# A power on GpSimd for the inverse deviation, and both products for maxima directly behind the scores

### What does this kernel compute?

```python
def _layernorm(x, gamma, beta):
    mu = jnp.mean(x, axis=-1, keepdims=True)
    var = jnp.mean(jnp.square(x - mu), axis=-1, keepdims=True)
    return (x - mu) * jax.lax.rsqrt(var + LN_EPS) * gamma + beta
...
q_in = _layernorm(decoder_hidden, gamma, beta)
kv_in = _layernorm(encoder_output, gamma, beta)      # encoder_output: 32 x 1500 x 128
q = q_in @ Wqkv[:D_MODEL].T
k = kv_in @ Wqkv[D_MODEL:2 * D_MODEL].T
v = kv_in @ Wqkv[2 * D_MODEL:].T
...                                                  # 16 heads of 8, rotary embedding on q and k
scores = jnp.einsum('bhqd,bhkd->bhqk', q, k) * SCALE
scores = scores + _temporal_bias(L_q, L_kv)[None, None, :, :]
attn = jax.nn.softmax(scores, axis=-1)
attended = jnp.einsum('bhqk,bhkd->bhqd', attn, v)
```

### What was edited?

The guess on ScalarE goes. GpSimd scales the variance, raises it to the power -1/2 and computes the shift, in five steps in place of eight. In each slot of TensorE's list all products for maxima stand directly behind the scores; before, the second one stood behind keys, values or transposes.

```diff
-RSTD_STEPS = 8
+RSTD_STEPS = 5
...
-def guess(act, at, n):
-
-    act.wait_ge(at["var_made"], VAR_STEPS * (n + 1))
-    positive(act, at["rstd_made"], RSTD_STEPS * n)
-    act.activation(at["guess"][:], at["square"][:], ACT.Ln, scale=1.0 / D).then_inc(at["guess_made"], 1)
-    act.wait_ge(at["guess_made"], 2 * n + 1)
-    act.activation(at["guess"][:], at["guess"][:], ACT.Exp, scale=-0.5).then_inc(at["guess_made"], 1)
-
-
 def inverse_deviation(pool, at, n):
 
-    y, v, a, mean, rstd, shift = (at[m][:] for m in ("guess", "square", "newton", "mean", "rstd", "shift"))
-    low, one_half, minus = (at["whole"][:, m, :] for m in range(3))
-    pool.wait_ge(at["guess_made"], 2 * (n + 1))
-    steps = ((a, y, y, ALU.mult), (a, a, v, ALU.mult), (a, a, low, ALU.mult), (a, a, one_half, ALU.add),
-             (rstd, y, a, ALU.mult), (mean, at["stats"][:, :, 1], at["stats"][:, :, 4], ALU.add),
-             (mean, mean, minus, ALU.mult), (shift, mean, rstd, ALU.mult))
+    scaled, v, mean, rstd, shift = (at[m][:] for m in ("scaled", "square", "mean", "rstd", "shift"))
+    share, minus_half = (at["whole"][:, m, :] for m in range(2))
+    pool.wait_ge(at["var_made"], VAR_STEPS * (n + 1))
+    steps = ((scaled, v, share, ALU.mult), (rstd, scaled, minus_half, ALU.pow),
+             (mean, at["stats"][:, :, 1], at["stats"][:, :, 4], ALU.add),
+             (mean, mean, minus_half, ALU.mult), (shift, mean, rstd, ALU.mult))
...
@@ -582,9 +573,6 @@
-                if n == 21:
-
-                    guess(act, start, 0)
...
@@ -1032,8 +1020,9 @@
                     n, js = units(p, c)
-                    if live(i, n):
-                        maxima(i, n, js[0])
+                    for j in js:
+                        if live(i, n):
+                            maxima(i, n, j)
                     if c in (0, 4, 8) and live(i, p + 2):
                         keys(i, p + 2, c // 4)
...
                         pe.transpose(psum[0:NMX, BX, 0:128], mx1[:], ident).then_inc(gT_made, 1)
-                    for j in js[1:]:
-                        if live(i, n):
-                            maxima(i, n, j)
...
@@ -1085,8 +1071,6 @@
-                    if c == 0 and later(i, p + 3):
-                        guess(act, start, seq(i, p + 3))
```

More of the change, by code:

```diff
@@ L157 @@
 CTX_GOT = 16 * NB
-CONTEXT_ARRAYS = ("stats", "apart", "square", "mean", "guess", "newton", "rstd", "shift")
-CONTEXT_SIGNALS = ("stats_made", "var_made", "guess_made", "rstd_made", "xn_made")
+CONTEXT_ARRAYS = ("stats", "apart", "square", "mean", "scaled", "rstd", "shift")
+CONTEXT_SIGNALS = ("stats_made", "var_made", "rstd_made", "xn_made")
 def variance(dve, at, n):
@@ L736, in _ @@
             pool.memset(start["vx"][:], 1.0)
-            for m, value in enumerate((-0.5 / D, 1.5, -0.5)):
+            for m, value in enumerate((1.0 / D, -0.5)):
                 pool.memset(start["whole"][:, m, :], value).then_inc(whole_made, 1)
@@ L790, in _ @@
             deviations(3)
-            pool.wait_ge(whole_made, 3)
+            pool.wait_ge(whole_made, 2)
             inverse_deviation(pool, start, 0)
@@ L1661, in decoder_layer @@
         start = {"xin": k.sb("xin", [128, 2, NC, D]), "tab": k.sb("tab", [128, 2, S]),
-                 "vx": k.sb("cross_vx", [CH, 2, NC, VROW]), "whole": k.sb("whole", [CH, 3, NC]),
+                 "vx": k.sb("cross_vx", [CH, 2, NC, VROW]), "whole": k.sb("whole", [CH, 2, NC]),
                  "qh": k.sb("q_high", [128, N], F32R),
```

### What does the profiler show before the change?

How to read it: one execution, slowest core, us unless ns; L and a number is a source line. 1 busy time by engine, 2 the same in 40 slices (tenths; PEclk the granted TensorE clock), 3 DMA queues, 4 the chain that set the end, 5 groups by cost and what they waited for, 6 DMA issues and landing times. The chain is left out here.

```text
span 1215.9 us, 32634 instructions
## 1 busy us (share of the span) xinstructions
PE 980.8 (81%) x11068; PEld 719.6 (59%) x11068; DVE 781.5 (64%) x1926; ACT 841.0 (69%) x1384; POOL 726.9 (60%) x783
## 2 busy tenths in 40 slices
PE   6974478989999999999999999999999977630660
PEld 4543146667666776766767776676676766630540
DVE  6453377777777777777777777777777731660015
ACT  5633348888888888888888888888888753220322
POOL 6531367667777767777776777777677730117150
PEclk9885569999999999999999999999999997855785
DMA  6102545666666666666666666666665654701114
GB/s 205 53 16 42 94 106 138 160 170 173 168 176 163 165 156 174 170 169 172 164 162 160 175 170 169 171 160 167 159 178 143 151 146 159 236 5 33 40 32 97
DMA packets 85961, 168.55 MB, mean 139 GB/s; under 512 B 25706, under 2 KB 49690, under 8 KB 85400
## 3 DMA queue, kind: packets, MB, share of 16 engines
q1 hardware_dynamic: 83672, 164.67, 53.1%
q0 software_dynamic: 1664, 2.31, 0.7%
q10 hardware_dynamic: 576, 0.92, 0.2%
HBM read 80.50 MB, written 13.95 MB: 78 GB/s over the span
## 5 line engine op out<-in xcount | busy, mean ns | idle before, releaser
L1128 DVE TENSOR_REDUCE b_mx<-psum 128x1 f32<-128x500 f32 x672 | 442.7, 674 | 190.2 <-PE psum L1026 183.8
L1086 ACT ACTIVATE b_prob<-psum 125x896 f32<-125x896 f32 x384 | 352.2, 918 | 100.2 <-PE psum L978 99.9
L1026 PE MATMUL psum<-b_khi,b_qmax 128*128 128x500 f32 x672 | 287.7, 447 | 20.2 <-DVE b_mx L1128 10.8
L978 PE MATMUL psum<-b_qstack,b_stack 123*125 123x224 f32 x1536 | 251.5, 286 | 7.9 <-DMA b_qstack<-bias_nodes 3.7
L978 PEld LDWEIGHTS psum<-b_qstack,b_stack 123*125 123x125 f32 x1536 | 211.5, 189 | 56.5 <-issue 37.1
L961 PEld LDWEIGHTS psum<-b_prob,cross_vx 125*32 125x32 f32 x6144 | 141.4, 110 | 90.9 <-issue 86.5
L961 PE MATMUL psum<-b_prob,cross_vx 125*32 125x112 f32 x6144 | 188.7, 263 | 1.0 <-ACT b_o L1069 0.5
L1195 POOL TENSOR_TENSOR b_kt<-b_kt,tab 128x500 f32<-128x500 f32 x96 | 120.9, 1259 | 100.3 <-DVE b_kt L1136 100.3
L209 ACT ACTIVATE xin<-xin,ctx_shift,ctx_rstd 125x128 f32<-125x128 f32 x384 | 172.9, 487 | 4.2 <-POOL ctx_shift L201 4.2
L1188 POOL TENSOR_TENSOR b_qstack<-b_qs,ct 96x896 fp32r<-96x896 f32 x96 | 159.9, 1679 | 0.0
L1026 PEld LDWEIGHTS psum<-b_khi,b_qmax 128*128 128x128 f32 x672 | 125.3, 195 | 52.0 <-DVE b_mx L1128 45.7
(11 more groups left out here) (195 smaller groups left out, 1028.4 us busy)
## 6 DMA issues: line engine op xcount, KB each, us to landing
b_stack<-b_khi SPq DMA_DIRECT2D x256, 187.5 KB, 3.0
b_qstack<-bias_nodes SPq DMA_DIRECT2D x384, 91.0 KB
xin<-ctx_in SPq DMA_DIRECT2D x96, 256.0 KB, 2.8
b_stack<-b_klo SPq DMA_DIRECT2D x128, 187.5 KB, 3.5
c_w<-w SPq DMA_DIRECT2D x2, 2048.0 KB, 11.9
o_sums<-b_o SPq DMA_DIRECT2D x16, 224.0 KB, 2.5
c_o<-o_sums SPq DMA_DIRECT2D x4, 896.0 KB, 7.6
b_qs<-xq_split SPq DMA_DIRECT2D x96, 28.0 KB, 1.9
```

What stands on the lines that cost most here:

```text
L978: mm = pe.matmul(psum[0:CH, 2 * (c % 2) + g // 2, GC * (g % 2):GC * (g % 2 + 1)], stack[0:97 + 2 * HAT, n % 2, g, c * CH:(c + 1) * CH], qs ...
L1026: pe.matmul(psum[:, BK + (seq(0, n) * NU + j) % 2, 0:KB], qmax[:, n % 2, :, :].rearrange("p h q -> p (h q)")[:, 128 * m:128 * (m + 1)], kh ...
L1086: act.activation(prob[:, c % 4, :].rearrange("p (a c) -> p a c", a=2), psum[0:CH, 2 * (c % 2):2 * (c % 2) + 2, 0:HALF], ACT.Exp).then_inc( ...
L1128: dve.tensor_reduce(mx[:, m, r:r + 1], psum[:, BK + (seq(0, n) * NU + j) % 2, 0:KB], AX.X, ALU.max)\
```

### How long did it take before?

| what | value |
|---|---|
| time before, median of 3 runs | 1218.28 us (1217.87 to 1222.14) |
| the profiled execution's own time | 1217.66 us |
| its span in the trace | 1215.9 us |
| busy, TensorE / ScalarE / VectorE / GpSimd | 980.8 / 841.0 / 781.5 / 726.9 us |
| reductions for maxima, VectorE, L1128 | 672 of 674 ns |
| products for maxima, TensorE, L1026 | 672 of 447 ns |
| exponentials of the scores, ScalarE, L1086 | 384 of 918 ns |
| table loads of ScalarE at L183 and L185 | 32 and 32, 1283 ns each |
| one power on GpSimd in the self-attention, L754, 112x4 | 1008 ns |
| one step of the inverse deviation on GpSimd, L201, 125x12 | 209 to 227 ns |

### What did the forecast say?

TensorE was taken to bound most slots and ScalarE the first three, then TensorE alone. 29 items x 1.4 = 41 us, perhaps 1 us more at the start, the order's effects cancelling, gave 1176 us, between 1160 and 1194 us.

### Faster or slower?

Faster: a run takes 0.59% less time than it did.

The changed kernel takes 1213.43 us (median of 16 runs, 1210.32 to 1221.79) against 1220.27 us of the kernel before in the same comparison: a ratio of 0.9941 with a 95% interval of 0.9924 to 0.9959. It is 0.6% faster, where 3.5% was forecast.

The account below looks back on a forecast made before the run.

Parts of the forecast that it names:

- that with the loads gone TensorE alone sets the pace: Cross-attention stage: without the two table loads ScalarE needs 22.5 us per item, so TensorE, busy 24.49 of 26.10 us, bounds it.
- what ScalarE's loads cost: First three cross-attention slots: two 1.28 us loads hold back the copy of the values; TensorE stands still for 1.26 us.
- The forecast of 1.4 us per item: Cross-attention, each item: the 1.26 us wait and a little of TensorE's other idle time, 1.61 us in all, are gained.
- that the gain and the cost of the new order cancel: Products for maxima side by side: 0.1 or 0.2 us gained for shared-bank copies, set against longer waits for VectorE's bank.
- The feared wait of one whole reduction in each of seven slots: Second products: TensorE waits out 0.674 us in seven slots, 4.7 us per item, ending about 1308 us; slower, chance 0.02.
- that ScalarE's busy figure left out its table loads: Cross-attention: ScalarE's 22.89 us busy omits two loads of 1.28 us, so it is occupied about 25.4 of 26.1 us.
- GpSimd's power is off the path: Inverse deviation in cross-attention: GpSimd now computes a power, but starts earlier and has slack; no size given.

### Why was the prediction wrong?

The main cause: the change removed TensorE's wait for ScalarE and with it the time that hid a DMA. In each item VectorE now waits about 1.9 us until the last third of the context of a later item has been loaded (43.8 us in 23 waits between 300 and 900 us; no such wait before), its reductions of maxima are held up behind that wait, and TensorE waits 24.1 us for them in place of the 25.0 us that it waited for the copy of the values before. The period, one item's time, stayed (26.46 us before, 26.56 us after). With nothing but that load issued ahead of the copies of the keys, the changed kernel took 1184.21 us (ratio to before 0.9669) and its period fell to 25.39 us; with only the first statistics moved one slot later on VectorE (a slot is one of the 12 parts of a period) it took 1180.08 us (0.9697).

- *Wrong, and the step that failed: that with the loads gone TensorE alone sets the pace.* It was drawn from busy times and from the waits that existed. VectorE was 77% busy and showed no wait for a load, so the order of its list did not enter the forecast. But its first statistics came only 0.4 us after the last third had landed (647.82 and 647.4 us in the period read). Without TensorE's wait slot 2, the third of the period, shrank from 4.29 to 2.90 us. Counted from that slot's scores, VectorE reached the statistics after 5.13 us in place of 6.96 us, while SyncE issued the load about 3.2 us after them in both kernels, so it became no earlier. The wait was not even for data that the statistics read: it asks for all three thirds, and the first pair needs only the first, which had landed 5.5 us before VectorE began to wait (665.4 and 670.90 us).
- *Right: what ScalarE's loads cost.* The two table loads per item held up the copy of the values, and TensorE's wait of 1.26 us behind it went with them. The forecast of 1.4 us per item is what the power is worth once nothing else comes in the way: the power without the new order, with the load in time, took 1174.85 us (0.9648), a period of 25.11 us, 1.35 us less.
- *Wrong in size: that the gain and the cost of the new order cancel.* The prediction set 0.1 or 0.2 us of gain for the shared bank against longer waits for VectorE's banks, and put the sum at nothing. Alone, the order left the time where it was (1221.85 us, a ratio of 0.9995, 0.9971 to 1.002), though its period in the trace was 26.64 us in place of 26.46 us; beside the late load it did not show either (1214.55 us for the power without it, 1213.43 us for the whole change). But with the load in time it cost 0.28 us per item, 25.39 us in place of 25.11 us, and the whole change with that one repair is worth 1.07 us per item, not 1.4. That 1174.85 us lies so near the 1176 us forecast for the whole change is in part luck: it was reached without the new order. The feared wait of one whole reduction in each of seven slots, 4.7 us per item, did not come: with the late load out of the way none of TensorE's products waits for a reduction, and only its weight loads show such waits, 0.4 us at most and 31.3 us in 94 waits between 300 and 900 us.
- *Wrong without consequence: that ScalarE's busy figure left out its table loads.* It fell by 84.7 us, which only fits if they were in it. ScalarE was thus occupied for 22.9 of 26.1 us, not 25.4, and needs 20.6 us now, not 22.5. The wait that the loads caused was read from the timeline, and stands.
- *Right: GpSimd's power is off the path.* It takes 2.28 us, but starts without waiting for ScalarE, and its result kept ScalarE waiting for 1.1 us in the whole kernel.
- *Open: the 0.6% that was gained.* In the profiled executions the first item's sums are copied out at 218.4 us before and at 212.3 us after. From there to the last copy the time is the same, 800.9 us, as two long periods at the start offset what the later ones gained. The kernels with the power start the first copy at 207.5, 210.4, 211.9, 212.3 and 218.5 us, those without it at 218.4, 222.2 and 223.3 us, so the run-up gained in most of them; but the granted clock differs there as well (0.56 before and 0.78 after between 140 and 170 us), and no run separates the two.

The Trainium skill states in "Perfetto Trace Analysis", section "Tensor Engine Instruction (MATMUL, LD_WEIGHTS)", that ScalarE, VectorE and GpSimd execute strictly in the order of their lists. The trace agrees: while the statistics waited until 672.92 us, no reduction went ahead of them.

### What carries over to other kernels?

Before counting the removal of a wait as gained time, look at the loads that landed during it: measure how long each lay ready before its first reader, since here a margin of 0.4 us did not outlive a slot that became 1.39 us shorter. Look also at what a wait asks for: here it asked for three loads where the next instruction read one, though a narrower wait was not run. A statistic that is needed much later should not stand ahead of work that frees another engine's banks, if it can wait for a DMA; placing it one slot later gave 2.5% beyond the change, as the quotient of the two ratios to before (0.9697 / 0.9941 = 0.9755). A load that is waited for soon is better issued ahead of bulk copies that only the next period needs. And a small cost can hide behind a larger wait: the new order looked free until the load was in time, and cost 0.28 us per item then, so each part of a change is to be priced again once the wait is gone.

### What did the runs show of the hardware?

A power on GpSimd took 1.008 us for 4 columns (112x4) and 2.279 us for 12 (125x12), while a product of 125x12 took 0.21 us. From these two sizes alone, each further column costs an estimated 0.16 us. The 256 KB of a third of the context landed 2.8 us after the issue in the median; issued right behind three copies of 187.5 KB they took 3.4 us in the period read before and 3.8 us in the one after, and 3.1 us when issued ahead of these copies. The Trainium skill gives in "ScalarE: Activation LUTs", section "What ACT_TABLE_LOAD costs", 1283 ns for a table load, which the trace shows to the digit, and a drain of about 1380 ns beside it, of which this trace shows nothing: at 638.34 us the load of the logarithm's table begins, and at 641.15 us the exponential already runs, two loads of 1.28 us and one activation of 0.21 us later:

```profile
639.63 0.21 ACT L183 ACTIVATE ctx_guess<-ctx_square 125x12 f32<-125x12 f32 x1
...
641.15 0.21 ACT L185 ACTIVATE ctx_guess<-ctx_guess 125x12 f32<-125x12 f32 x1
```
